# Hyperbolic attention: row minima kept by the clamp, squares of distances shared by ACT and DVE

## What was changed

The clamp now runs head by head with a second operation, a minimum, whose result over the row is accumulated into an extra column behind the unit's columns (one for each head). All the element-wise steps of the chain then run over columns and extra columns together, so that this extra column ends as the square of the row's smallest distance, and the exponential takes it, scaled, as its bias. The square of the distance is a plain product on DVE for units of odd number, and a Square activation on ACT for even ones. z^2 is made on POOL alone (before, DVE made that of every third unit). The copy of both PSUM banks of transposed weights is one instruction on DVE (before, one bank each on DVE and ACT). Buffers are laid out anew to make room for the extra columns.

```diff
-    by_pool = [i % 3 != 0 for i in range(NU)]
+    by_dve = [i % 2 == 1 for i in range(NU)]
...
+    def used(v, i):
+        return v[:, 0:units[i][4] * (keys(i) + 1)]
+
+    def minima(v, i):
+        n = units[i][4] * keys(i)
+        return v[:, n:n + units[i][4]]
...
         # on DVE
-                dve.tensor_scalar(by_head(near[i % SLOTS], i), psum[:, j0:j0 + nj, 0:keys(i)], 1.0 + 1e-7, None,
-                                  ALU.max).then_inc(over, 1)
+                z = near[i % SLOTS]
+                for jj in range(nj):
+                    dve.tensor_scalar(by_head(z, i)[:, jj, :], psum[:, j0 + jj, 0:keys(i)], 1.0 + 1e-7, 3e38, ALU.max, ALU.min,
+                                      accum_out=minima(z, i)[:, jj:jj + 1]).then_inc(over, 1)
-                dve.tensor_tensor(weight[i % SLOTS][:, 0:n], z, z, ALU.mult).then_inc(wready, 1)
...
             def square(i):
+                if not by_dve[i]:
+                    return
                 dve.wait_ge(far, i + 1)
-                for jj in range(units[i][4]):
-                    d = by_head(near[i % SLOTS], i)[:, jj, :]
-                    c = i % SLOTS * 4 + jj
-                    dve.tensor_tensor_reduce(out=d, in0=d, in1=d, scale=-2.0 / D16 ** 0.5, scalar=-3e38, op0=ALU.mult,
-                                             op1=ALU.max, accum_out=most[:, c:c + 1]).then_inc(squared, 1)
+                d = used(near[i % SLOTS], i)
+                dve.tensor_tensor(d, d, d, ALU.mult).then_inc(squared_dve, 1)
...
-                n = min(block_of(i), 4) * P
-                dve.tensor_copy(turned_w[i % 2][:, 0:n], psum[:, 4, 0:n]).then_inc(copied_a, 1)
+                n = block_of(i) * P
+                dve.tensor_copy(turned_w[i % 2][:, 0:n], psum[:, 4:6, :].rearrange("p a n -> p (a n)")[:, 0:n]).then_inc(copied, 1)
...
         # on ACT
+            def square(i):
+                if by_dve[i]:
+                    return
+                act.wait_ge(far, i + 1)
+                d = used(near[i % SLOTS], i)
+                act.activation(d, d, ACT.Square).then_inc(squared_act, 1)
...
-                act.activation(less[:, c:c + nj], most[:, c:c + nj], ACT.Copy, scale=-0.5).then_inc(negated, 1)
+                act.activation(least[:, c:c + nj], minima(near[i % SLOTS], i), ACT.Copy,
+                               scale=1.0 / D16 ** 0.5).then_inc(shifted, 1)
...
-                act.copy(turned_w[i % 2][:, T:n], psum[:, 5, 0:n - T]).then_inc(copied_b, 1)
...
                 if i < NU:
                     root(i)
+                if 0 <= i - 1 < NU:
+                    square(i - 1)
                 if 0 <= i - 2 < NU:
                     exponentiate(i - 2)
-                if 0 <= i - 3 < NU:
-                    copy_second(i - 3)
...
         # on POOL
             def times_itself(i):
-                if not by_pool[i]:
-                    return
```

More of the change, by code:

```diff
@@ L155, in decoder_layers @@
     hide_above, hide_below = sb("hide_above", [P, P], BF16), sb("hide_below", [P, P], BF16)
-    x, xh, xa, xo = (sb(n, [P, QT, C]) for n in ("x", "xh", "xa", "xo"))
-    xT = sb("xT", [P, KT, T])
-    cT, cnT = sb("cT", [P, 1, TC]), sb("cnT", [P, 1, TC])
+    x, xa, xo = (sb(n, [P, QT, C]) for n in ("x", "xa", "xo"))
+    x_pair, c_pair = sb("x_pair", [P, 4, T]), sb("c_pair", [P, 2, TC])
+    xh = x_pair[:, 0:2, :].rearrange("p a (b n) -> p (a b) n", n=C)
+    xT = x_pair[:, 2:4, :]
+    cT, cnT = c_pair[:, 0:1, :], c_pair[:, 1:2, :]
     yT = sb("yT", [P, HG, T])
@@ L1315, in decoder_layers @@
         xa, xh, xo, yT, yT2
+    e.x_pair, e.c_pair = x_pair, c_pair
     with nc.Fori(0, B, hint_back_edge=True) as b:
@@ L2143, in hyperbolic_attention @@
     heads_by = [sum(u[4] for u in units[:i + 1]) for i in range(NU)]
[L2144 to L2149, removed]
-    by_pool = [i % 3 != 0 for i in range(NU)]
-    turned_w = [e.work[:, 4096 + i * 1024:5120 + i * 1024] for i in range(2)]
-    most, less = (e.stats[:, :, :].rearrange("p a b -> p (a b)")[:, i * 24:(i + 1) * 24] for i in range(2))
+    SLOTS, SIZE = 5, 1024 + J
+    halves_of_parts = e.parts2[:, :].bitcast(F32)
+    near = [e.vbig[:, VW:VW + SIZE], halves_of_parts[:, 0:SIZE], halves_of_parts[:, SIZE:2 * SIZE],
+            e.c_pair[:, :, :].rearrange("p a n -> p (a n)")[:, 0:SIZE], e.x_pair[:, :, :].rearrange("p a n -> p (a n)")[:, 0:SIZE]]
+    exps = e.prob[:, :, :, :].rearrange("p i a n -> p (i a n)")
+    weight = [exps[:, i * SIZE:(i + 1) * SIZE] for i in range(3)] + \
+        [e.work[:, 5120 + i * SIZE:5120 + (i + 1) * SIZE] for i in range(2)]
+    turned_w = [e.work[:, 4096:5120], xo[:, :, :].rearrange("p t n -> p (t n)")]
+    by_dve = [i % 2 == 1 for i in range(NU)]
+    least = e.stats[:, :, :].rearrange("p a b -> p (a b)")[:, 0:SLOTS * J]
     def keys(i):
@@ L2159, in block_of @@
         return units[i][4] * (units[i][2] + 1)
+    def used(v, i):
[3 more added lines that the diff above has]
+        return v[:, n:n + units[i][4]]
     def by_head(v, i):
         return v[:, 0:units[i][4] * keys(i)].rearrange("p (j n) -> p j n", n=keys(i))
[L2164 to L2167, removed]
+    with stage(nc, "Da", "scored", "over", "wready", "logged", "rooted", "summed", "far", "squared_dve", "squared_act", "shifted", "exped", "masked", "turned",
+               "copied", "weighed", "dc", "lifted", "gathered", "inverted", "spread_in", "divided") as (
+            block, scored, over, wready, logged, rooted, summed, far, squared_dve, squared_act, shifted, exped, masked, turned,
+            copied, weighed, dc, lifted, gathered, inverted, spread_in, divided):
         @block.tensor
@@ L2173, in score @@
                 if q:
-                    pe.wait_ge(over, last_unit[q - 1] + 1)
+                    pe.wait_ge(over, heads_by[last_unit[q - 1]])
                 for j in range(J):
@@ L2187, in turn @@
                 if i:
-                    pe.wait_ge(copied_a, i)
-                    pe.wait_ge(copied_b, two_banks[i - 1])
+                    pe.wait_ge(copied, i)
                 for b in range(block_of(i)):
@@ L2196, in weigh @@
                 _q, g, t, j0, nj = units[i]
-                pe.wait_ge(copied_a, i + 1)
-                pe.wait_ge(copied_b, two_banks[i])
+                pe.wait_ge(copied, i + 1)
                 if g >= 2 and i == ends[g - 1] + 1:
@@ L2236, in above_one, with copy @@
                     dve.wait_ge(exped, heads_by[i - SLOTS])
-                dve.tensor_scalar(by_head(near[i % SLOTS], i), psum[:, j0:j0 + nj, 0:keys(i)], 1.0 + 1e-7, None,
-                                  ALU.max).then_inc(over, 1)
-            def times_itself(i):
-                if by_pool[i]:
-                    return
[L2243 to L2247, removed]
-                dve.tensor_tensor(weight[i % SLOTS][:, 0:n], z, z, ALU.mult).then_inc(wready, 1)
-            def square(i):
-                dve.wait_ge(far, i + 1)
-                for jj in range(units[i][4]):
-                    d = by_head(near[i % SLOTS], i)[:, jj, :]
-                    c = i % SLOTS * 4 + jj
-                    dve.tensor_tensor_reduce(out=d, in0=d, in1=d, scale=-2.0 / D16 ** 0.5, scalar=-3e38, op0=ALU.mult,
-                                             op1=ALU.max, accum_out=most[:, c:c + 1]).then_inc(squared, 1)
-            def copy_first(i):
+                z = near[i % SLOTS]
[4 more added lines that the diff above has]
+                if not by_dve[i]:
+                    return
+                dve.wait_ge(far, i + 1)
+                d = used(near[i % SLOTS], i)
+                dve.tensor_tensor(d, d, d, ALU.mult).then_inc(squared_dve, 1)
+            def copy(i):
                 dve.wait_ge(turned, i + 1)
@@ L2269, in _ @@
             above_one(0)
-            times_itself(0)
             for i in range(NU + 8):
@@ L2273, in _ @@
                     above_one(i + 1)
-                    times_itself(i + 1)
                 if 0 <= i - 2 < NU:
@@ L2277, in _ @@
                 if 0 <= i - 3 < NU:
-                    copy_first(i - 3)
+                    copy(i - 3)
                 if i - 5 in ends:
@@ L2290, in log_of_square @@
             def log_of_square(i):
[L2291 to L2295, removed]
+                act.wait_ge(wready, i + 1)
+                w_ = used(weight[i % SLOTS], i)
                 act.activation(w_, w_, ACT.Ln, bias=e.minus_one[:, :]).then_inc(logged, 1)
@@ L2299, in root @@
                 act.wait_ge(logged, i + 1)
-                w_ = weight[i % SLOTS][:, 0:units[i][4] * keys(i)]
+                w_ = used(weight[i % SLOTS], i)
                 act.activation(w_, w_, ACT.Exp, scale=0.5).then_inc(rooted, 1)
@@ L2304, in distance, with square @@
                 act.wait_ge(summed, i + 1)
-                d = near[i % SLOTS][:, 0:units[i][4] * keys(i)]
+                d = used(near[i % SLOTS], i)
                 act.activation(d, d, ACT.Ln).then_inc(far, 1)
-            def exponentiate(i):
-                nj, c = units[i][4], i % SLOTS * 4
```

(45 more changed lines are left out.)

## The computation

```python
tq, sq = _expmap0_split(q)
tk, sk = _expmap0_split(k)
neg_inner = einsum('bhie,bhje->bhij', tq, tk) - einsum('bhid,bhjd->bhij', sq, sk)
dist = arccosh(maximum(neg_inner, 1.0 + 1e-07))
scores = -dist ** 2 / sqrt(D)              # D = 16, 16 heads
scores = where(causal, scores, -inf)
attn = softmax(scores, axis=-1) * spike_mask
y = einsum('bhij,bhjd->bhid', attn, v)
```

## The kernel as it stood

| | |
|---|---|
| median of three runs | 4291.71 us (4282.75 to 4298.61) |
| profiled execution, its own time | 4278.36 us |
| its span | 4276.6 us |
| TensorE busy | 3428.9 us (80%) |
| DVE busy | 2225.2 us (52%) |
| ACT busy | 1647.2 us (39%) |
| POOL busy | 928.3 us (22%) |

### Its profile

How to read it: one execution, slowest core, us unless ns; L and a number is a source line. 1 busy time by engine, 2 the same in 40 slices (tenths; PEclk the granted TensorE clock), 3 DMA queues, 4 the chain that set the end, 5 groups by cost and what they waited for, 6 DMA issues and landing times. The chain is left out here.

```text
span 4276.6 us, 56648 instructions
## 1 busy us (share of the span) xinstructions
PE 3428.9 (80%) x21582; PEld 1882.1 (44%) x21582; DVE 2225.2 (52%) x4246; ACT 1647.2 (39%) x2459; POOL 928.3 (22%) x1011
## 2 busy tenths in 40 slices
PE   3887678898787588888886688988876788975997
PEld 2423453336324345245334445254234534254886
DVE  3464766553565855634557765634647665540111
ACT  1343653243343733333344632433436533411221
POOL 0200642101201722011104612011105421032111
PEclk9989789999899799999898799999898899967999
DMA  4111102201202011111102012011111022034554
GB/s 81 38 56 62 13 18 65 63 25 34 65 12 74 1 43 60 44 36 43 52 25 55 1 43 84 19 41 38 56 59 16 1 81 58 10 126 141 173 173 164
DMA packets 242482, 239.79 MB, mean 56 GB/s; under 512 B 111726, under 2 KB 209244, under 8 KB 239900
## 3 DMA queue, kind: packets, MB, share of 16 engines
q1 hardware_dynamic: 231344, 214.02, 16.9%
q10 hardware_dynamic: 7116, 11.77, 0.8%
q0 software_dynamic: 3744, 10.26, 0.6%
HBM read 167.24 MB, written 68.76 MB: 55 GB/s over the span
## 5 line engine op out<-in xcount | busy, mean ns | idle before, releaser
L857 ACT ACTIVATE prob<-psum 128x1024 f32<-128x1024 f32 x384 | 372.2, 1021 | 557.2 <-PE psum L777 557.2
L1184 ACT ACTIVATE prob<-psum 128x1024 f32<-128x1024 f32 (+3 forms) x384 | 331.6, 914 | 436.1 <-PE psum L1104 436.1
L898 DVE TENSOR_REDUCE scr<-psum 128x1 f32<-128x512 f32 x576 | 371.5, 686 | 215.3 <-PE psum L764 211.4
L1222 DVE TENSOR_REDUCE stats<-psum 128x1 f32<-128x512 f32 (+3 forms) x576 | 334.3, 620 | 163.5 <-PE psum L1092 158.2
L1104 PE MATMUL psum<-stack 32*128 32x512 f32 (+3 forms) x1536 | 210.2, 618 | 64.4 <-ACT prob L1184 34.4
L774 PE MATMUL psum<-stack 32*128 32x512 f32 x1536 | 227.2, 661 | 32.2 <-DVE xo L888 24.7
L395 PE MATMUL psum<-ident 128*128 128x128 f32 x1736 | 217.5, 285 | 14.6 <-PEq L1809 9.6
L395 PEld LDWEIGHTS psum<-ident 128*128 128x128 f32 x1736 | 211.6, 201 | 24.5 <-issue 23.6
L805 PE MATMUL psum<-prob,ones_f 128*32 128x512 f32 x1536 | 208.1, 609 | 0.0
L1119 PE MATMUL psum<-prob,vbig 128*32 128x512 f32 (+3 forms) x1536 | 189.5, 566 | 4.2 <-ACT prob L1184 4.2
L2789 DVE TENSOR_SCALAR yg<-psum,xg 128x256 f32<-128x256 f32 x46 | 22.2, 484 | 307.1 <-PE psum L2743 307.1
(11 more groups left out here) (449 smaller groups left out, 6695.5 us busy)
## 6 DMA issues: line engine op xcount, KB each, us to landing
ew<-in_L_ffn_W SPq DMA_DIRECT2D x46, 1024.0 KB, 7.6
stack<-q_terms SPq DMA_DIRECT2D x144, 128.0 KB, 2.4
w_mlp<-in_L_xattn_a_li_w SPq DMA_DIRECT2D x16, 1024.0 KB, 7.3
q_terms<-parts SPq DMA_DIRECT2D x96, 128.0 KB, 2.1
stack<-k_terms SPq DMA_DIRECT2D x72, 128.0 KB, 2.7
w_mlp<-k_terms SPq DMA_DIRECT2D x36, 256.0 KB, 4.5
w_mlp<-a_terms SPq DMA_DIRECT2D x36, 256.0 KB, 5.2
a_keys<-stack SPq DMA_DIRECT2D x4, 2048.0 KB, 6.3
```

The source lines that it names most:

```text
L857: act.activation(prob[:, i % 4, :, :], psum[:, 2 * p:2 * p + 2, :], ACT.Exp, scale=scale).then_inc(exped, 1)
L898: dve.tensor_reduce(found[:, c:c + 1], ring(i), AX.X, ALU.max).then_inc(freed, 1)
L1184: act.activation(prob[:, i % 4, :, q0:T], psum[:, 2 * p:2 * p + 2, q0:T], ACT.Exp, scale=scale).then_inc(exped, 1)
L1222: dve.tensor_reduce(found[:, c:c + 1], ring(i)[:, 0:keys_of(t)], AX.X, ALU.max).then_inc(freed, 1)
```

## A guess before measuring

In the attention stage no engine is full, so waits between engines set its length. Half of ACT's 22.2 us wait, taken as 11.5 us a batch, four times, is 46 us off 4291.7: 4245 us, range 4204 to 4282.

## On the chip

The kernel needs nearly the same time, 0.49% less.

The changed kernel takes 4270.9 us (median of five, 4266.78 to 4278.39) against 4291.71: the ratio is 0.9951, with a 95% interval of 0.9936 to 0.9966. It is faster, by 21 us: inside the stated range, near its upper end, but less than half of the 46 us that were forecast. In the profiled executions the four attention stages (each from the end of ACT's copies of the key strips to the last division) take 578.2 us before and 557.4 after, 20.8 us less, as much as the medians differ. The two profiled executions as a whole are only 11.6 us apart (4276.6 and 4265.0), for the first stage starts at 452.6 us before and at 460.8 after.

A forecast was written before the change was run, and what follows sets the result against it.

The forecast's parts named there:

- the stated range: For the whole kernel's time after the change: 4204 to 4282 us, around a predicted 4245 us.
- the 46 us that were forecast: Saving over four attention stages: half of ACT's 22.2 us of waiting, taken as 11.5 us a batch, four times.
- The direction: Whole kernel faster, 4245 us against 4291.7, 1.1% less; chance of slower by over 0.5% was 0.09.
- within 0.5%: Case of the whole kernel's time staying within 0.5% of before, chance 0.22; faster by over 0.5% had 0.69.
- ACT's wait for DVE's squares would no longer arise: Before ACT's small bias activation: 11.5 + 10.7 = 22.2 us idle would go, with DVE well under 100 us.
- the stretched square that it showed: On DVE: a 512-column square took 2.37 us, begun during POOL's addition and product; a like one took 0.68.
- ACT comes out even, copies against squares: On ACT: loses about 20 copies, some 9.6 us a batch, and gains 12 squares, some 10.4 us.
- POOL gets 12 us of products a batch: POOL takes DVE's 8 products of 512 to 1024 columns, some 12 us more a batch, reaching 111 us.
- Half of ACT's 22.2 us of waiting is kept, because POOL as the fullest engine takes back the other half: In ACT and POOL's ring, part of the wait returns as ACT waiting for POOL; 11.5 us a batch saved.
- The strongest way to the other side: POOL already ends its ring with ACT; its 12 us add in full, saved wait only moves there: 4340 us.

## Looking back

### Why the prediction was wrong in its size

The main cause of the measured outcome: half of the squares of distances are now made by ACT, which needs them, so ACT no longer waits for DVE to come round to them (22.2 us in the first batch before, 5.1 after; with all squares put back on DVE as plain products the kernel took 4292.27 us, the time of before). Most of what that frees is lost because DVE, in program order, still waits at the copy of an older unit's transposed weights while a scored unit waits for its clamp: moving that copy one step later in the changed kernel, and nothing else, gave 4232.93 us. With the products of every third unit on DVE, the later copy took 7.5 us off a stage at an equal granted clock of 0.77 (137.3 to 129.8 us).

**The direction** was right: faster, at a ratio of 0.9951. At 0.49% it lies at the edge of what the forecast called "within 0.5%", to which it gave a chance of 0.22, against 0.69 for more.

**ACT's wait for DVE's squares would no longer arise:** that was nearly right, 22.2 to 5.1 us in the first batch. Its cause was read wrongly. The forecast laid it to the squares and their collisions with POOL (the stretched square that it showed had begun in the middle of a product of POOL's, 516.77 to 518.97 us; the addition only followed). In the kernel before, moving only DVE's copy took 13.6 of 21.6 us from it in the fourth batch. The squares were late, for the greater part, because DVE stood at a copy ahead of them.

**ACT comes out even, copies against squares:** that was right within 2 us, 105.8 to 107.4 us of work in the first batch.

**POOL gets 12 us of products a batch** was right for the products: the groups of the first batch add up to 31.5 us before and 44.3 after. But POOL's work as a whole rose only by 6.4 us, to 105.0 and not to 111, since its additions went from 52.2 to 48.7 us and its cuts from 16.3 to 13.8, with fewer DVE squares in their way (with all squares put back on DVE, POOL's work was 112.3 us a stage).

**Half of ACT's 22.2 us of waiting is kept, because POOL as the fullest engine takes back the other half:** this is the step that failed. Half is 11.1 us, or 44 us in four batches (the forecast wrote 11.5 and 46); measured were 20.8 / 4 = 5.2. That the wait would come back as ACT waiting for POOL was right. The reason was not: the forecast looked at how busy each engine is, and named POOL's work. With the products of every third unit put back on DVE, POOL had about 9 us a batch less to do (95.7 against 104.9, mean of four) and the kernel took 4275.34 us, no less than the changed one. POOL was not full; it waited 10 to 16 us a batch for clamps beyond the first unit's. In the fourth batch, between ACT's first logarithm and its last exponential, ACT's wait for DVE fell by 16.0 us (21.6 to 5.6), its wait for POOL rose by 9.2 (5.7 to 14.9) and its work by 2.2 (104.2 to 106.4, overlaps counted once): 4.6 us net of a stretch of 132.7 us. In the first batch it is 17.1 less, 6.9 and 2.3 more, 7.9 net. With DVE's copy one step later in both kernels, the change is worth about 44 us by an estimate from the two ratios (0.9844 / 0.9947, give or take some 13 us) and 32.2 us by the four stages: a large part of what was missing stood behind that copy.

**A freed DVE does no harm** was the unsaid assumption. DVE's work fell to 73 of 137 us, and its idle time stands mostly in one place: 54.1 us at the copies in the fourth batch, against 19.4 before. In program order that wait passes to whatever stands behind it: in a stretch of the first batch DVE sat idle for 3.77 us ahead of a copy, and a clamp started 2.4 us after its input was there.

**The strongest way to the other side** was 4340 us, with POOL's added products on top in full and ACT's wait only moved to POOL. It did not come, since POOL's work rose by 6.4 us and not by 12, and did not set the pace; but 9.2 of the 16.0 us that ACT no longer waited for DVE in the fourth batch did move to POOL.

### What to carry to other kernels

Before work is moved off an engine, look at where it sits idle in program order, and at what stands behind that place with its input ready: idle time on an engine with room to spare can be the wait of the full ones. When a trace shows a chain of waits (here ACT for POOL, POOL for DVE's clamp, DVE for TensorE's transposes), follow it to the instruction that stands in the way of the others, and try the order before the load: one copy moved one step later took the ratio from 0.9951 to 0.9844, about twice what the whole change had brought. And take the same edit to the kernel before, to see whether the change made the wait or only laid it bare.

### What the runs showed of the hardware

In the changed kernel one DVE square of 770 columns took 1.81 us, where two others of its width took 0.96: it started at 578.49 in the middle of a POOL addition that ended at 579.48, and ended at 580.30, about its own length after that. The Trainium skill, page "SBUF — State Buffer", section "Who interferes with whom", states that a DVE instruction with two SBUF inputs contends with a GpSimd instruction that reads SBUF, and that issue order decides who blocks; the trace agrees, with 0.85 us more on this square, the later of the two.

POOL's product of 1028 columns with itself took 1.90 us at 492.15 us, with DVE idle, and its addition of two tiles of that width 2.37 us. The clamp with its accumulated minimum took 0.68 us for 512 columns, plus 0.08 us to read the accumulator out.

The third and fourth batch of the changed kernel took 3 to 4 us longer than the first two, at a mean granted clock of 0.70 against 0.74 and 0.75; with the products of every third unit put back on DVE, three stages at 0.72 to 0.73 took 141.2 to 141.6 us and one at 0.77 took 137.3. In the kernel before, stages at 0.73 and 0.78 differed by 0.9 us. DVE's copies, which hold up the clamps, wait for TensorE's transposes, so TensorE's pace may now show in the time; that is not shown.
